# Taking the unread products of the last stage out of a decoder kernel

## The edit

Ten entries leave the table `BUSY`: eight for the norms of the last stage (71 products per lane and pass), 7 for the turn in its retention and 2 for the quantised layer. So 80 unread products per lane and pass, or 640 in the kernel, are no longer issued. Everything else stays, the entries for the earlier stages among it.

```diff
-BUSY = {'first1': 2, ..., 'first norm': 5, 'last norm 0': 9, 'last norm 1': 12, 'last norm 2': 9, 'last norm 3': 12, 'last norm 4': 12, 'last norm 5': 8, 'last norm 7': 1, 'last norm 8': 8, 'retention turned': 7, 'quant whole': 2, 'taken': 20, ...}
+BUSY = {'first1': 2, ..., 'first norm': 5, 'taken': 20, ...}
```

More of the change, by code:

```diff
@@ L812 @@
 MIDDLE = "nfnfnfnfnfnfnfnfnfnffnfnfnnfnnfnnnffffnfnffnffnn"
-BUSY = {'first1': 2, 'dil_sum0': 7, 'wide scores1': 8, 'lead norm': 10, 'near norm': 1, 'dil_peaks1': 12, 'dil_peaks0': 2, 'lead product': 5, 'wide start': 2, 'gate': 7, 'back0': 3, 'first3': 1, 'first0': 1, 'first norm': 5, 'last norm 0': 9, 'last norm 1': 12, 'last norm 2': 9, 'last norm 3': 12, 'last norm 4': 12, 'last norm 5': 8, 'last norm 7': 1, 'last norm 8': 8, 'retention turned': 7, 'quant whole': 2, 'taken': 20, 'chosen': 5, 'choice start': 8, 'choice same': 4, 'choice bit': 3, 'choice rank': 40}
+BUSY = {'first1': 2, 'dil_sum0': 7, 'wide scores1': 8, 'lead norm': 10, 'near norm': 1, 'dil_peaks1': 12, 'dil_peaks0': 2, 'lead product': 5, 'wide start': 2, 'gate': 7, 'back0': 3, 'first3': 1, 'first0': 1, 'first norm': 5, 'taken': 20, 'chosen': 5, 'choice start': 8, 'choice same': 4, 'choice bit': 3, 'choice rank': 40}
 LAST = "nnfnnfnfnfnfnfnfnfnfnfnfnfnfnffnnnfnffnfnfnfnfnfnfnfnfnfnfnfnnfnfnffnfnfnfnfnfnfnfnfnfnfnfnfnnfnfnffnfnnffnfnfnfnfnfnfnfnfnfnfnfnfnfnfnfnfnfnfnfnfnfnfnfnfnfnfnfnfnfnfnfnfnfnfnfnfnfnfnfnffnfnfnfnffnffnnfnnff"
```

## What the kernel has to compute

```python
x = _layernorm(x + _L2_attn_ref(x, ...))             # long convolution, gated
x = _layernorm(x + _L2_xattn_ref(x, ctx, ctx, ...))  # attention over 64 context rows
x = _layernorm(x + _L2_ffn_ref(x, rhs))              # quantised layer
x = _layernorm(x + _L3_attn_ref(x, ...))             # retention
x = _layernorm(x + _L3_xattn_ref(x, ctx, ...))       # cross, self attention, feed forward
x = _layernorm(x + _L3_ffn_ref(x, ...))              # ternary layer
```

```python
# retention
out = jnp.einsum('bhst,bhtd->bhsd', qk, vr).transpose(0, 2, 1, 3)
out = (out - mu) / jnp.sqrt(var + 1e-05)
return (jax.nn.silu(g) * out.reshape(...)) @ Wo + bo
# quantised layer
q_lhs = jnp.clip(jnp.round(lhs / lhs_scale), -INT8_MAX, INT8_MAX).astype(jnp.int8)
acc = jax.lax.dot_general(q_lhs, q_rhs, ...)
return acc.astype(jnp.float32) * lhs_scale * rhs_scale
```

## Where the time went without the edit

| what | value |
|---|---|
| time, median of 3 runs | 3225.58 us (3220.93 to 3229.11) |
| profiled execution: its own time, span | 3235.79 us, 3233.8 us |
| TensorE matmul busy | 2542.1 us (79%) |
| VectorE, ScalarE, GpSimd busy | 1690.1, 998.0, 355.6 us |
| unread products, whole kernel (L2609) | 368.0 us busy, 2664 instructions |
| unread products from 1640 us on | 1229 instructions in the trace |
| mean granted TensorE clock of the span | 0.904 of full |

### Profiler output for the unedited kernel

One profiled execution on the slowest core, in us unless ns is written; L12 is line 12 of the kernel. 1 busy time (PEld: TensorE's weight loads), 2 busy tenths in 40 slices (PEclk: granted clock), 3 DMA queues, 4 the chain that ended last, 5 costly groups with the idle time before them and its releaser, 6 DMA issues.

```text
span 3233.8 us, 51781 instructions
## 1 busy us (share of the span) xinstructions
PE 2542.1 (79%) x22430; PEld 1797.2 (56%) x22430; DVE 1690.1 (52%) x4079; ACT 998.0 (31%) x1389; POOL 355.6 (11%) x605
## 2 busy tenths in 40 slices
PE   4666468888888887886677789777897777987778
PEld 3444156777777776664555455554555555555454
DVE  5666735656665654603376532665426654176541
ACT  4444312222232222031233432324323243232432
POOL 0111000111001100073110001100011000010000
PEclk8887559999999998897899999989999998998999
DMA  2000000000000000225400000000000000000000
GB/s 85 1 1 3 0 1 2 8 8 8 1 8 8 8 8 14 86 42 111 128 1 1 1 7 1 1 1 1 7 1 1 1 1 7 1 1 1 1 1 26
DMA packets 39349, 48.06 MB, mean 15 GB/s; under 512 B 7169, under 2 KB 36369, under 8 KB 38354
## 3 DMA queue, kind: packets, MB, share of 16 engines
q1 hardware_dynamic: 33490, 40.43, 4.2%
q0 software_dynamic: 5632, 4.33, 1.0%
HBM read 31.82 MB, written 12.91 MB: 14 GB/s over the span
## 4 chain that ended last, share of the span: by engine, by line
PE 55%; DVE 29%; ACT 7%; issue 4%; POOL 3%; DMA 1%; SPq 0%; DVEq 0%; another core or an unknown queue 0%; POOLq 0%; ACTq 0%
PE banks L2408 7%; DVE wide_area L2284 5%; PE banks L2609 4%; PE banks L878 3%; DVE wide_area L1758 2%; PE banks L1378 2%; PE banks L2182 2%; PE banks L2397 2%; PE banks L870 2%; PE banks L1177 2%; DVE weights L2101 2%; PE banks L1343 2%; PE banks L1411 1%; PE banks L1685 1%; DVE xs L907 1%
## 5 line engine op out<-in xcount | busy, mean ns | idle before, releaser
L2609 PE MATMUL banks<-wA 128*128 128x128 f32 x2664 | 368.0, 292 | 4.0 <-ACT xf L939 2.1
L2609 PEld LDWEIGHTS banks<-wA 128*128 128x128 f32 x2664 | 341.6, 205 | 22.5 <-issue 15.4
L899 DVE BATCH_NORM_STATS2 stats<-banks 128x6 f32<-128x128 f32 x208 | 46.2, 284 | 338.6 <-PE banks L878 315.1
L2284 DVE TENSOR_REDUCE wide_area<-banks 128x8 f32<-128x2048 f32 x64 | 146.7, 2293 | 105.0 <-PE banks L2182 105.0
L914 POOL TENSOR_TENSOR rstd<-moments,eps 128x4 f32<-128x4 f32 x56 | 11.2, 199 | 1417.6 <-DVE moments L903 1417.1
L2265 ACT ACTIVATE weights<-banks 128x2048 f32<-128x2048 f32 x64 | 120.1, 1877 | 102.4 <-PE banks L2191 102.4
L1758 DVE TENSOR_REDUCE wide_area<-banks 128x16 f32<-128x1024 f32 x80 | 94.1, 1218 | 46.1 <-PE banks L1671 45.6
L1724 ACT ACTIVATE weights<-banks 128x2048 f32<-128x2048 f32 x32 | 59.6, 1876 | 99.0 <-PE banks L1685 99.0
L2408 PE MATMUL banks<-wide_area,big 128*128 128x512 f32 x192 | 85.7, 592 | 0.0
L2101 DVE TENSOR_TENSOR weights<-banks,wC 128x2048 f32<-128x2048 f32 x32 | 72.2, 2286 | 22.7 <-PE banks L1988 22.7
L914 POOL TENSOR_TENSOR smalls<-smalls,eps 128x4 f32<-128x4 f32 x16 | 3.2, 199 | 727.9 <-DVE smalls L903 727.9
(11 more groups left out here) (765 smaller groups left out, 5964.4 us busy)
## 6 DMA issues: line engine op xcount, KB each, us to landing
big<-in_wE SPq DMA_DIRECT2D x1, 4096.0 KB, 12.6
weights<-long_kernel SPq DMA_DIRECT2D x8, 512.0 KB, 7.6
conv<-wide_area SPq DMA_DIRECT2D x16, 256.0 KB, 3.1
wC<-in_wC SPq DMA_DIRECT2D x1, 3012.0 KB, 15.2
wC<-in_wG SPq DMA_DIRECT2D x1, 2971.0 KB, 20.4
big<-in_wT SPq DMA_DIRECT2D x1, 2560.0 KB, 11.1
x_all<-in_xT SPq DMA_DIRECT2D x1, 2048.0 KB, 8.2
total<-spread SPq DMA_DIRECT2D x8, 256.0 KB, 2.3
```

Of the source, the lines that this page charges most:

```text
L899: dve.bn_stats(m.stats[:, i, :], self.tokens(i)).then_inc(*sg.up("dve", f"stats{i}"))
L2284: return dve.tensor_reduce(m.peaks[:, k % 2, :, :].rearrange("p t (r c) -> p r t c", r=4)[:, :, :, SPARE[j]], m.bank[:, :, :].rearrange("p ...
L2609: pe.matmul(bank[:, 0:P], m.ident, m.ident, start=True, stop=True)
```

## On the chip

Slower: a run takes 1.1% more time than it did.

| | before | after |
|---|---|---|
| median | 3225.58 us (3220.93 to 3229.47) | 3262.45 us (3248.96 to 3276.64) |
| ratio | | 1.0111, 95% interval 1.0072 to 1.0149 |
| profiled execution: its own time, span | 3235.79 us, 3233.8 us | 3276.64 us, 3274.6 us |
| mean granted clock of the span | 0.904 | 0.876 |
| unread products, whole kernel | 368.0 us busy | 203.3 us busy |

The kernel after is 36.9 us slower. Half-clock time is worked out from the granted clock of stretches of ten microseconds: twice what the clock lacks to 1.00, times the length. Five runs of the kernel after lie within 28 us of each other, those of before within 9 us.

What follows compares the result with a forecast made beforehand. The prediction took the last stage to be bound by a chain of waits alternating between TensorE and VectorE. Its sum was 3225.6 - 15 (late turns) + 50 (clock falls) + 8 (retention) = 3268.6 us, range 3226 to 3320.

Steps and rivals of the forecast that it cites:

- The products stand where TensorE would wait anyway: Last stage: about 145 us of TensorE's busy time disappears, but most of it stands where the engine would wait anyway.
- the two to four that the forecast had for a norm's wait: Last stage: without the products each of 56 norm waits becomes idle time of two to four microseconds.
- Late turns are saved: Last stage: three or four late turns per pass of both lanes, 3 to 5 us, times four passes; estimate -15 us.
- the example on which the term was built: A turn starting at 2049.33, 1.15 us after the scaling it needs was done at 2048.18.
- The clock falls more often: Norm waits of the last stage: 55% of 56 bring one more clock fall, 31 x 1.6 = 50 us added.
- The fall in the self attention on which the price was read: Attention rounds: 9.81 us, then 11.45 us with the granted clock at 0.83; one fall so costs 1.6 us.
- The low stretch at the end of a retention lasts longer: End of each retention: the low stretch may last about 2 us more in each of four passes, 8 us.
- The way to the other side: Last stage: surrounding real products hold the clock, only late turns are saved, 3212 us; faster by over 0.3% had chance 0.08.

## Review

### Why the prediction was right

The main cause of the measured outcome is the granted clock: without the unread products (multiplications that nobody reads, put in front of TensorE's waits) TensorE spent 362 us of 1600 to 3200 us at half clock, 143 us with them, and its remaining products took 96.7 us more busy time. That made the kernel 36.9 us slower, 3225.58 to 3262.45 us (ratio 1.0111, 1.0072 to 1.0149); 3268 us was forecast, with 3226 to 3320 as range. Counts of falls and half-clock time are from one execution of each kernel, 40.9 us apart. Point by point:

- **The products stand where TensorE would wait anyway, so taking about 145 us of them out gives little back.** Right. 164.7 us of busy time went with them. Where TensorE had waited 28.9 us for the scaling in front of the turns (the step in which it turns the tokens of a norm back to features), it then waited 118.4 us. That is 1.9 us for each of the 64 turns, a little under the two to four that the forecast had for a norm's wait.
- **Late turns are saved, 15 us.** Right in size only as long as the clock holds. With the blocks merely trimmed where they outlasted the wait, and norm 1's left whole, the kernel took 3209.27 us against 3224.45 us, 15.2 us faster (ratio 0.9957, 0.9943 to 0.9970); the stretches up to the turns behind the trimmed blocks were 13.3 us shorter. But the example on which the term was built was a wrong one: lane 0's turn of norm 1 was 1.15 us late, and nobody on the path waited for it. Behind it the quantised layer waits for VectorE, which reads the scaled tokens and not their turn. Shortening this block as well saved 6 us of lateness and, as far as two intervals that overlap a little can tell, cost time: 3213.91 us where the kernel before was at 3220.94 us, 7.0 us faster instead of 15.2. The clock fell to 0.68 behind it, where it is 1.00 with the block whole.
- **The clock falls more often, 31 times 1.6 us, 50 us.** The mechanism and the number of falls are right; that the price per fall held is in part luck. The record of the granted clock has 65 separate stretches at half clock between 1600 and 3200 us, 31 before: 34 more. The time at half clock grew by 219 us, 6.4 us for each further fall. The last stage took 48.4 us longer in these executions, and about 63 us with the 15 us of late turns added again: 1.4 to 1.9 us a fall, 0.22 to 0.29 us for each microsecond at half clock (estimates from these numbers). The fall in the self attention on which the price was read had lasted 3.4 us (clock 0.66 from 2230 to 2235 us) and cost 1.6 us, 0.48 us for each. So the falls lasted longer than the example, and a microsecond of them cost less. TensorE did not stand idle in them, it was busy in 302 of the 362 us. But not all of that was on the path: of the chain that ended last TensorE had 260 of the 362 us and VectorE 77, against 113 and 27 of 143 us before. Halving the clock can cost at most half of the 147 us more that TensorE has there, 74 us (an estimate).
- **The low stretch at the end of a retention lasts longer, 8 us.** Right in size for the retention, but the quantised layer had no term. Without the products of the retention's turn and of the quantised layer the kernel took 3235.21 us against 3220.94 us, 14.3 us more (ratio 1.0042, 1.0028 to 1.0056). The clock stayed at 0.50 from 2130 to 2135 us, where it had been 0.80. In the profiled execution the stretches with the retention took 8.8 us more and those with the quantised layer 7.9 us more.
- **The way to the other side, real products hold the clock by themselves and the time is 3212 us.** It did not happen: the clock of the stage's stretches fell from 0.95 or 0.96 to 0.87 to 0.91.

With the norms' products alone out, the kernel took 3253.79 us against 3220.94 us, 32.9 us more. That it is the clock and not the missing instructions follows from the kernel in which every product stayed in its place but moved one column instead of 128: it took 3306.19 us against 3220.94 us, with 368 us at half clock. (Its 85.3 us are more than the 36.9 us because at half clock its blocks also outlast the waits: the turns end 41 us later in sum. That this is the whole of the difference was not tested.)

The rows show the clock near 1.00 or near 0.50 in short stretches: 0.50 from 2060 to 2065 us after, 1.00 in the self attention; values between belong to stretches with a change in them. The Trainium skill, "TensorE: Matmul & The Clock Gate", section "What's actually happening", names two states of the gate, 1.2 and 2.4 GHz; this case's trace agrees with it. The same page, section "Terms", puts the penalty at the time under throttle times the missing share of the clock. By that rule, the 219 us more at half clock would cost about 110 us (an estimate from the page's rule). The measurements decide against it here: 48.4 us net in the stage, about 63 us before savings, since part of that time was not on the path.

What is not settled: how much each place of the table is worth. Putting norm 1's products back in both lanes (96 of the 640) into the kernel after gave about 5.5 us by the medians (ratio to before 1.0100 instead of 1.0111), which is their even share, though the stretch around them had grown by 15.5 us; the two ratios are not clear of each other's interval. And the losses of the two parts, 32.9 and 14.3 us, add up to more than the 36.9 us of the whole, which lies between 23 and 48 us.

### What to carry to other kernels

Unread products in a wait pay where they keep the granted clock up and end before the operand is there; count a fall of the clock at what it costs in that stretch, not at what it costs where TensorE is the limit. Before counting a late instruction as a gain to be had, look who waits for it: here a turn that was 1.15 us late was off the path, and trimming the block before it brought the clock down. A block that outlasts its wait should be trimmed only where its successor on TensorE is then released sooner; that gave 15.2 us (ratio 0.9957) here.

### What the runs showed of the hardware

- A busy TensorE did not hold the clock here. With products of one column, the same weights of 128 columns loaded each time, it was busy for 4.53 of 5 us, and the granted clock was 0.50; from 1600 to 3200 us half-clock time was 368 us, as without any of these products (362).
- One column is hardly cheaper than 128 here: 18 such instructions took 2.07 us at full clock, 18 of 128 columns 2.17 us. In both kernels the weight load in front took 192 ns (median). The Trainium skill, "TensorE: Matmul & The Clock Gate", section "LDWEIGHTS (loading the stationary operand)", says that a load's time goes by the columns of the weights; the two kernels had equal weights and equal load times, which fits, and no run here varied them.
- The time of one kernel varies with its clock from run to run: five runs of the kernel after took 3248.96 us (mean clock 0.888) to 3276.64 us (0.876), five of before 3220.93 to 3229.47 us. A clock that falls often does not always bring this spread: five runs with only norm 1's products put back, 255 us at half clock, took 3254.78 to 3257.16 us.
- The falls do not always come at the same places. In the stretches of the stage where two kernels were the same, one profiled execution had 27 us at half clock and the other 61 us, and took 13 us less there.
